# Tokens sorted into eight full blocks instead of fifteen padded ones, with block-expert pieces summed in place

### Which function is being tuned?

```python
x = x + tanh(g_xattn[0]) * xattn(layernorm(x), ctx_1024, ctx_1024, Wq, bq, Wk, bk, Wv, bv, Wo, bo)
# second half, with h = layernorm(x)
logits = einsum('bsd,ed->bse', h, router_w) + router_b
probs = softmax(logits)
weights, top1 = max(probs, -1), argmax(probs, -1)
y_all = einsum('bsd,eod->bseo', h, expert_w) + expert_b
y = take_along_axis(y_all, top1[:, :, None, None], axis=2)[:, :, 0, :]
x = x + tanh(g_ffn[0]) * y * weights[:, :, None]
```

### Which lines change?

The sorted buffer has no padding: 1024 rows in eight blocks, an expert starting wherever the one before ends, so it is not cleared. A block may hold several experts; the work is cut into pieces, a block with one expert each, at most fifteen in a round. Each block is normalised and turned once, eight a round. ScalarE then copies the two halves of a piece's block, picked by a register, to a ring of four (`piece_x`), and TensorE makes fifteen products as before. A row's share in a piece is its weight where the piece's expert is its own, else zero; VectorE works the shares out (`pieces`, `shares`) and adds each product times its share to the block's rows, in place. GpSimd scatters eight finished blocks a round, block n after piece n + 7. Beside this the third convolution product (`convolve(3)`), the slots of the first round and its ranks change places, two bias additions on GpSimd come later, turns of tokens, logits and some spectra go by halves, and one idle product before the last logits is gone.

```diff
-            sp.wait_ge(s["zero_ok"], 1)
-            sp.wait_ge(s["token_ok"], 2)
-            for r in range(2):
-                rows = sorted_x[r].rearrange("(p n) w -> p n w", p=P)
-                for c in range(C):
-                    sp.dma_start(rows[:, :, c * P:(c + 1) * P], zero[:, :].unsqueeze(1).to_broadcast([P, BLOCKS, P])).then_inc(s["cleared"], 16)
-                sp.dma_start(rows[:, :, D:], part["spare"].rearrange("p (r n w) -> p r n w", r=2, n=BLOCKS)[:, r]).then_inc(s["cleared"], 16)
             for r in range(2):
                 sp.wait_ge(s["eb_ok"], 1) if r == 0 else wait(sp, "n_ok", B - 1)
                 sp.wait_ge(s[f"scattered{r}"], 16 * TILES)
-                for g, (a, b) in enumerate(GROUPS):
-                    sp.dma_start(xs[r][g], sorted_x[r][a * P:b * P].rearrange("(n p) w -> p n w", p=P)).then_inc(xs_in[r][g], 16)
-            sp.wait_ge(s["out_done"], 16 * 2 * BLOCKS)
+                for k in range(TURNS):
+                    sp.dma_start(xs[r][:, 2 * k:2 * k + 2], sorted_x[r][2 * k * P:2 * (k + 1) * P].rearrange("(n p) w -> p n w", p=P)).then_inc(xs_in[r][k], 16)
+            sp.wait_ge(s["out_done"], 16 * 2 * TILES)
...
+                    wait(pool, "final_ok", r, n + E)
+                    rows = xs[r][:, n]
...
             correlate(1)
-            add_bias(0)
-            add_bias(1)
+            wait(pool, "xc_ok", 2)
             add_bias(2)
...
             convolve(0)
             correlate(3)
             convolve(1)
+            add_bias(0)
+            add_bias(1)
             convolve(2)
             convolve(3)
...
+                wait(act, "sum_done", B - 1)
                 wait(act, "block_turned", r, k + 1)
-
-                wait(act, "block_done", r, k - 3) if k >= SLOTS else wait(act, "block_done", r - 1)
-                n = min(2, BLOCKS - 2 * k) * D
-                act.copy(halves[k % SLOTS][:, 0:n], block_ps[:, 0:n]).then_inc(s["bt_ok"], 1)
+                act.copy(halves[r][:, 2 * k * D:2 * (k + 1) * D], block_ps[:, :]).then_inc(s["bt_ok"], 1)
+
+            def blocks_of_pieces(r):
+                wait(act, "expert_ok", r)
+                _, half = nc.values_load_multi_w_load_instructions(half_int[0:1, r, 0:PIECES], engines=[act.engine], min_val=0, max_val=C * (TILES - 1),
+                                                                   skip_runtime_bounds_check_because="a minimum bounds it")
+                return half
+
+            def pieces_out(r, k, half):
+
+                wait(act, "m_ok", B - 1)
+                wait(act, "bt_ok", r, min(k + 1, TURNS))
+                turned = halves[r].rearrange("p (h t) -> p h t", t=P)
+                for n in range(2 * k, min(2 * k + 2, PIECES)):
+                    if k >= 2:
+                        wait(act, "block_done", r, k - 1)
+                    elif r == 1:
+                        wait(act, "block_done", 0, PAIRS - 1 + k)
+                    act.copy(piece_x[:, n % 4], turned[:, bass.ds(half[n], C)]).then_inc(s["piece_ok"], 1)
...
+            for r in range(2):
+                blocks_norm(r, 0)
+                blocks_norm(r, 1)
+                half = blocks_of_pieces(r)
+                for k in range(PAIRS):
+                    if k < TURNS:
+                        blocks_out(r, k)
+                    pieces_out(r, k, half)
+                    if k + 2 < TURNS:
+                        blocks_norm(r, k + 2)
...
                 dve.tensor_reduce(slot[:, :], cells, AX_X, ALU.add).then_inc(s["slot_ok"], 1)
...
+                wait(dve, "slot_ok", r, 6)
                 dve.tensor_copy(index[:, r], slot[:, :]).then_inc(s["index_ok"], 1)
 
-                dve.tensor_tensor(owners, nblocks[:, 2].unsqueeze(1).to_broadcast([P, BLOCKS, E]),
-                                  table["number"].unsqueeze(2).to_broadcast([P, BLOCKS, E]), ALU.is_le).then_inc(s["slot_ok"], 1)
-                wait(dve, "slot_ok", r, 10)
-                dve.tensor_reduce(whose[:, :], owners, AX_X, ALU.add).then_inc(s["owner_ok"], 1)
+            def pieces(r):
...
+                dve.tensor_tensor(ends[:, 1], ends[:, 0], n, ALU.add).then_inc(s["end_ok"], 1)
+                wait(dve, "end_ok", r, 1)
+                dve.tensor_tensor(cells, square(ends[:, 1], 2), square(table["edge"], 1), ALU.is_gt).then_inc(s["end_ok"], 1)
+                wait(dve, "end_ok", r, 2)
+                dve.tensor_reduce(ends[:, 2], cells, AX_X, ALU.add).then_inc(s["end_ok"], 1)
+                wait(dve, "end_ok", r, 3)
+                dve.tensor_tensor(ends[:, 2], ends[:, 2], table["place"], ALU.add).then_inc(s["end_ok"], 1)
+                wait(dve, "end_ok", r, 4)
+                dve.tensor_tensor(passed, ends[:, 2].unsqueeze(1).to_broadcast([P, PIECES, E]),
+                                  table["number"].unsqueeze(2).to_broadcast([P, PIECES, E]), ALU.is_lt).then_inc(s["end_ok"], 1)
+                wait(dve, "end_ok", r, 5)
+                dve.tensor_reduce(whose[:, :], passed, AX_X, ALU.add).then_inc(s["owner_ok"], 1)
                 wait(dve, "owner_ok", r)
                 dve.tensor_scalar(owner[:, r], whose[:, :], float(E - 1), part["owner"], ALU.min, ALU.is_equal).then_inc(s["expert_ok"], 1)
-                dve.tensor_scalar(whose_int[:, r, 0:BLOCKS], whose[:, :], float(E - 1), None, ALU.min).then_inc(s["expert_ok"], 1)
-
-            def blocks_final(r, k):
+                dve.tensor_scalar(whose_int[:, r, 0:PIECES], whose[:, :], float(E - 1), None, ALU.min).then_inc(s["expert_ok"], 1)
+                dve.tensor_scalar(mark[:, r], whose[:, :], -1.0, float(E), ALU.mult, ALU.add).then_inc(s["expert_ok"], 1)
+                dve.tensor_tensor(where[:, :], table["number"], whose[:, :], ALU.subtract).then_inc(s["expert_ok"], 1)
+                wait(dve, "expert_ok", r, 4)
+                dve.tensor_scalar(half_int[:, r, 0:PIECES], where[:, :], float(C), float(C * (TILES - 1)), ALU.mult, ALU.min).then_inc(s["expert_ok"], 1)
+                dve.tensor_scalar(row_int[:, r, 0:PIECES], where[:, :], float(TILES - 1), None, ALU.min).then_inc(s["expert_ok"], 1)
+                dve.tensor_tensor(chosen_block[:, r], where[:, :].unsqueeze(2).to_broadcast([P, PIECES, TILES]),
+                                  table["place"].unsqueeze(1).to_broadcast([P, PIECES, TILES]), ALU.is_equal).then_inc(s["expert_ok"], 1)
+
...
+                dve.tensor_tensor(match[:, :, :], column(EXPERT), mark[:, r].unsqueeze(2).to_broadcast([P, PIECES, TILES]), ALU.is_equal).then_inc(s["match_ok"], 1)
+                wait(dve, "match_ok", r, 1)
+                dve.tensor_tensor(match[:, :, :], match[:, :, :], chosen_block[:, r], ALU.mult).then_inc(s["match_ok"], 1)
+                wait(dve, "match_ok", r, 2)
+                dve.tensor_tensor(match[:, :, :], match[:, :, :], column(WEIGHT), ALU.mult).then_inc(s["match_ok"], 1)
+                wait(dve, "match_ok", r, 3)
+                dve.tensor_reduce(share[:, r], match[:, :, :], AX_X, ALU.add).then_inc(s["share_ok"], 1)
...
+                                                                   skip_runtime_bounds_check_because="a minimum bounds it")
+                return rows
+
+            def pieces_final(r, k, rows):
                 wait(dve, "block_done", r, k + 1)
-                for n in range(2 * k, min(2 * k + 2, BLOCKS)):
-                    row = xs[r][n // 4][:, n % 4]
-                    dve.scalar_tensor_tensor(row[:, 0:D], expert_ps[k % 2][:, n % 2 * D:n % 2 * D + D], row[:, WEIGHT:WEIGHT + 1], row[:, 0:D],
+                wait(dve, "share_ok", r)
+                for n in range(2 * k, min(2 * k + 2, PIECES)):
+                    row = xs[r][:, bass.ds(rows[n], 1)].rearrange("p a w -> p (a w)")[:, 0:D]
+                    wait(dve, "final_ok", r, n)
+                    dve.scalar_tensor_tensor(row, expert_ps[k % 2][:, n % 2 * D:n % 2 * D + D], share[:, r, n:n + 1], row,
                                              ALU.mult, ALU.add).then_inc(s["final_ok"], 1)
 
...
             residual(1)
-            convolve(3)
+            token_variances(1)
             token_roots(0)
-            token_variances(1)
             token_roots(1)
             router(0)
+            convolve(3)
             probabilities(0)
+            slots(0)
             residual(2)
+            pieces(0)
             token_variances(2)
-            slots(0)
             token_roots(2)
             residual(3)
             token_variances(3)
...
             router(1)
             probabilities(1)
             slots(1)
-            blocks_final(0, 0)
-            blocks_final(0, 1)
-            blocks_final(0, 2)
-            for k in range(3, PAIRS):
-                blocks_final(0, k)
+            pieces(1)
+            first = rows_of_pieces(0)
+            shares(0)
             for k in range(PAIRS):
-                blocks_final(1, k)
+                pieces_final(0, k, first)
+            second = rows_of_pieces(1)
+            shares(1)
+            for k in range(PAIRS):
```

(146 more changed lines are left out.)

93 lines of the change are left out of this document (35 added, 58 removed).

### Where does the old version spend its time?

How to read it: one execution, slowest core, us unless ns; L and a number is a source line. 1 busy time by engine, 2 the same in 40 slices (tenths; PEclk the granted TensorE clock), 3 DMA queues, 4 the chain that set the end, 5 groups by cost and what they waited for, 6 DMA issues and landing times.

```text
span 192.2 us, 2725 instructions
## 1 busy us (share of the span) xinstructions
PE 170.7 (89%) x886; PEld 135.8 (71%) x886; DVE 122.8 (64%) x346; ACT 73.4 (38%) x160; POOL 80.7 (42%) x77
## 2 busy tenths in 40 slices
PE   7999989968999999997999999989729999899920
PEld 7978475858856665965779888887217888688810
DVE  1798798999588868408669888996800333233320
ACT  2265855640726530323042211403046664963100
POOL 0037026199040532700003030057477577777771
PEclk9999999999999999999999789999985999999995
DMA  5997993000399990000000000012298496233221
GB/s 198 359 372 228 361 328 153 0 0 3 106 242 126 189 174 2 0 0 0 3 0 0 0 0 3 2 55 94 74 311 300 101 366 236 98 113 109 101 90 55
DMA packets 23453, 23.80 MB, mean 124 GB/s; under 512 B 5104, under 2 KB 20976, under 8 KB 23184
## 3 DMA queue, kind: packets, MB, share of 16 engines
q1 hardware_dynamic: 21232, 17.57, 34.3%
q0 software_dynamic: 2208, 6.07, 8.6%
HBM read 13.57 MB, written 10.06 MB: 123 GB/s over the span
## 4 chain that ended last, share of the span: by engine, by line
PE 40%; DVE 12%; DMA 3%; issue 3%; ACT 2%; POOL 2%; POOLq 1%; DVEq 0%; ACTq 0%; SPq 0%
PE bank L1130 14%; PE bank L1111 4%; PE bank L1061 4%; DMA early<-sorted_x 2%; PE bank L1051 2%; PE bank L1126 2%; PE bank L1082 2%; PE bank L983 2%; PE bank L943 2%; PE bank L1004 2%; POOL out_dram L365 2%; DVE x_rows L750 1%; DVE stats L600 1%; PE bank L945 1%; PE bank L948 1%
## 5 line engine op out<-in xcount | busy, mean ns | idle before, releaser
L1130 PE MATMUL bank<-ew_raw,m 128*128 x120 | 31.8, 395 | 0.0
L352 POOL DMA_INDIRECT sorted_x<-x_rows,index x16 | 15.6, 974 | 21.0 <-DVE root L611 14.2
L1130 PEld LDWEIGHTS bank<-ew_raw,m 128*128 128x128 f32 x120 | 21.7, 200 | 2.3
L339 POOL TENSOR_TENSOR vprod<-cc 128x512 f32<-128x512 f32 x4 | 6.5, 1617 | 31.9 <-DVE cc L650 31.9
L846 DVE SCALAR_TENSOR_TENSOR early<-bank,early 128x256 f32<-128x256 f32 x15 | 6.6, 480 | 19.0 <-PE bank L1130 18.9
L329 POOL TENSOR_TENSOR prod<-m 128x512 f32<-128x512 f32 x4 | 6.9, 1716 | 25.6 <-DVE m L650 25.6
L365 POOL DMA_INDIRECT out_dram<-early x15 | 14.4, 962 | 5.8 <-DVE early L846 3.0
L1051 PE MATMUL bank<-w_raw,vprod 128*128 128x256 f32 x64 | 16.4, 415 | 0.0
L365 POOL DMA_INDIRECT out_dram<-v_sb x15 | 14.4, 963 | 4.7 <-issue 2.7
L1111 PE MATMUL bank<-small,x_f 128*128 128x128 f32 x60 | 10.2, 294 | 6.2 <-ACT x_f L512 4.6
L521 ACT COPY m<-bank 128x512 f32<-128x512 f32 (+1 forms) x16 | 8.9, 557 | 15.7 <-PE bank L1111 9.0
(11 more groups left out here) (169 smaller groups left out, 368.1 us busy)
## 6 DMA issues: line engine op xcount, KB each, us to landing
sorted_x<-zero SPq DMA_DIRECT2D x4, 960.0 KB, 11.9
ctx_sb<-ctx_dram SPq DMA_DIRECT2D x4, 512.0 KB, 5.6
x_rows<-x_dram SPq DMA_DIRECT2D x4, 512.0 KB, 7.8
ew_raw<-ew_dram SPq DMA_DIRECT2D x1, 2048.0 KB, 11.8
early<-sorted_x SPq DMA_DIRECT2D x3, 520.0 KB, 4.7
v_sb<-sorted_x SPq DMA_DIRECT2D x3, 520.0 KB, 5.6
inv<-inv_table_dram SPq DMA_DIRECT2D x1, 1024.0 KB, 7.5
w_raw<-wqk_dram SPq DMA_DIRECT2D x2, 256.0 KB, 5.9
```

The lines of the kernel that those rows point to most:

```text
L352: pool.indirect_dma_start(sorted_x[r], bass.IndirectOffsetOnAxis(index[:, r, t:t + 1], 0), x_rows[:, 2 * r + t // S, t % S], None).then_in ...
L1130: mm = matmul(ps, halves[k % SLOTS][:, (n % 2 * C + c) * P:(n % 2 * C + c + 1) * P], w, start=False, stop=(c == C - 1))
```

### What were the times without the change?

| what | us |
| --- | --- |
| median of three runs | 194.22 (194.21 to 198.64) |
| the profiled execution's own time | 194.03 |
| its span | 192.2 |
| TensorE busy | 170.7 (89%) |
| VectorE busy | 122.8 (64%) |
| ScalarE busy | 73.4 (38%) |
| GpSimd busy | 80.7 (42%) |

### What happened to the run time?

The edit saved 4.0% of the run time.

The changed kernel took 187.58 us in the median of four runs (185.58 to 189.06), the kernel before 194.82 us beside it; the ratio is 0.9604 with a 95% interval of 0.9494 to 0.9714.

A forecast was written before the change was run, and what follows sets the result against it. The prediction took TensorE as the limit from about 145 to 183 us. Savings of 3.3 + 3.9 + 1.8 + 2.0 us less 3.3 us of charges gave 7.7 us, so 186.5 us, range 182.5 to 191.5 us.

The forecast's parts named there:

- its largest term: Ahead of the products: they would start near 141.5 us instead of 145.4 us, 3.9 us saved.
- TensorE sets the pace from 145 to 183 us: Both rounds: TensorE is the limit, a block costing 0.86 us of products and about 0.12 us of bias.
- the tail: End of the kernel: the last scatter ends some 3.3 us behind the last product, against 5.3 us; 2.0 us saved.
- Early indices as the larger part (3.9 us): Ahead of the products: indices 5 us earlier, first blocks reloaded by about 139 us, products starting 3.9 us sooner.
- The first two blocks at full clock: Start of products: without the pause the first two blocks avoid half pace, 1.71 us against 0.86 us; 1.8 us saved.
- Fewer turns: TensorE in the rounds: four pairs of turns a round instead of eight, about 1.7 us a round, 3.3 us in all.
- The boundary between the rounds: Start of round two: turn, copy and piece copy waited for in a row, charged at 1.5 us.
- The copies: In the rounds: fifteen added ScalarE copies a round, with 1.8 us charged for those TensorE waits for.
- the forecast's 5.3 us: End of the kernel before: how far its last scatter ends behind the last product, by the forecast.
- the charges: Costs set against the savings: 1.5 us for the round boundary and 1.8 us for copies, 3.3 us.
- The slower side: In the rounds: ScalarE's copies and VectorE's in-place sums set 1.4 us a piece, costing 12 us, 198 us; over 2% slower 0.06.

### Why was the prediction right in its time and wrong in its reasons?

The forecast of 186.5 us, against 187.58 us measured, came from a sum of 7.7 us; the main cause of the measured gain is another than its largest term.

**Main cause: the sort without padding, which takes 14 of 30 finishing scatters from GpSimd.** With the sort kept and nearly all reorderings put back the kernel took 188.0 us; beside it the kernel before took 195.47 to 198.34 us and the whole change 185.29 and 186.72 us. With the sort left out and every reordering kept, it took 191.66 us, although TensorE's products then ended 2.4 us earlier than in the changed kernel. In that run GpSimd issued 38 scatters back to back, one each 1.264 us, from 138.0 to 185.8 us, and the span ended at 189.8 us. With eight finishing scatters a round GpSimd waits for pieces instead (9.9 us idle in round two). Counted by scatters, the first finishing one of round two began 3.3 us later in the changed kernel than before (172.71 against 169.45 us), seven fewer at 1.27 us took 8.9 us less, and 1.0 us less passed behind the last one: that is the 6.6 us by which the span shrank. How much of the sort's gain is turns and how much is scatters was not run apart; with the early start of the run without the sort, the scatters decide alone.

**"TensorE sets the pace from 145 to 183 us" was the step that failed.** In the kernel before, GpSimd's thirty finishing scatters run from 150.3 to 188.2 us at 1.27 us each, while a block cost TensorE 1.20 us. Once, ahead of the first scatter of round two, GpSimd stood 0.12 us for its block. Up to there the two were level; from there on GpSimd was the slower. The chain of waits shows TensorE up to the last blocks and only three scatters behind it, which hides that their engine had been full for 38 us. I had the 1.27 us, used it for the tail alone, and never multiplied it by thirty. Of the Trainium skill, the page Perfetto Trace Analysis, section "DMA Instruction — SWDGE (GPSIMD)", says that the recorded end of such an instruction is the end of descriptor generation and not of the data's movement. The trace agrees: 0.96 us recorded, 2.4 us in the median to landing. So the row's time is GpSimd's issue cost, and it is the count of scatters that fills the engine.

**Early indices as the larger part (3.9 us) held by half.** The forecast had the scatter and the reload of the first blocks end before TensorE was through with the front part, at about 139 us. The first came true: the indices came 6.3 us earlier, and TensorE's 4.63 us of idling ahead of the first block turns, for reloaded blocks, were gone. But the front part lasted to 141.2 us. In the new order VectorE has only small work left while TensorE makes the second logits and idles 3.27 us; then the operations that cut round one into pieces stand ahead of the fourth residual, TensorE waits 1.99 us for it, and runs from 130 to 138 us at the half level of its clock. Moving those operations alone behind the last roots gave 182.7 us, 4.7 us less than the whole change, of which 2.3 us were there before the first of them and most of that by the clock. With the old order of convolution, slots and ranks back, indices 2.6 us later, the first blocks waited for the scatter and the reload again, and yet the products started 2.2 us sooner and the kernel took 184.77 us, 2.7 us less than the whole change: the fourth residual had come 2.6 us sooner. The half clock is not what sets these two apart, for that run showed it too (0.50 from 130 to 134 us).

**A lead that I did not forecast paid for part of that.** The early reorderings (bias additions, combinations of x, the first return to time by halves) brought the first logits forward by 3.1 us. With them taken back out of the whole change the time rose by 0.5 us only (187.99 us). That does not show the lead lost, for that run had the full clock from 106 to 110 us, where the trace of the whole change had 0.67, and its wait for the second logits was 1.7 us shorter for it. With the sort and the old order the early reorderings are worth 3.2 us (188.0 to 184.77 us, on two chips). Which of the three carries it was not tried.

**The terms of the sum.** The products began 2.4 us earlier, not 3.9. The first two blocks at full clock saved about the 1.8 us said (the first pair with its biases took 2.2 us in place of 4.0), though the half clock only moved ahead of the products, where the same work took TensorE 4.3 us longer than at full clock. Fewer turns, said to save 3.3 us in all, saved 1.4 us in round two and about 1.0 us in round one. The boundary between the rounds grew by 0.8 us against 1.5. The copies, charged 1.8 us, cost nothing that a row shows; TensorE's one wait inside a round, 0.3 us, was for the first in-place sums. The tail shrank by 0.8 us, not 2.0, and not in the way forecast: the last scatter ended 4.4 us behind the last product before and 4.6 us behind it after (the forecast's 5.3 us counts from the product before the last). Piece 8 is summed with its pair and one row behind the other, so the last eight scatters start 5.3 us ahead of the last product's end, not 6.9 us. What shrank is the time behind the last scatter, from 4.0 to 3.0 us, and why stays open. Errors of opposite sign met: -1.5 on the start, -1.2 on the tail, -0.9 on the turns, +2.5 on the charges. That the sum came out near the measured gain is luck.

The slower side, ScalarE's copies or the in-place sums as the pace, did not happen: pieces without turns follow each other in 0.98 us, which is the bare product and bias.

### What carries over to other kernels?

Multiply the issue time of a GpSimd scatter by the number of scatters in the stretch before calling another engine the limit; a chain of waits shows the last few only. Moving work out of the way of a result helps only if the engine that did it has something else to do: here the convolution filled a wait for another engine, and moving it opened that wait. When many edits come together, run the largest alone: here it was most of the gain, and taking one of the others back out gained 2.7 us more.

### What did the runs show of the hardware?

TensorE's granted clock fell from 106 to 110 us to 0.67, a part of the stretch at each of its two levels (2.4 and 1.2 GHz), while its records show it busy for 4.00 of 4.00 us; from 130 to 138 us it stayed at 0.50, also with no recorded gap, after the wait of 1.99 us. So a busy row is no proof of the full clock; the clock column has to be read beside it. Of the Trainium skill, the page TensorE: Matmul & The Clock Gate, Part 1, says that half rate is the default and that activity releases it; the fall after the wait agrees, and the one at 106 us has no wait in the rows to explain it. It also differed from trace to trace: the same work up to there showed 0.67 and 0.61 in the two traces of the changed kernel and 1.00 in the one with the cutting operations moved, which stand behind that stretch.
